# Mixture of experts over sorted blocks of 128 token rows in place of every expert over every token

### Which function is being tuned?

```python
E, K = (NUM_EXPERTS, EXPERTS_PER_TOK)        # 8, 2
scores = jnp.einsum('btd,de->bte', x, router_w).astype(jnp.float32)
routing_weights, routing_idx = jax.lax.top_k(jax.nn.softmax(scores, axis=-1), K)
routing_weights = (routing_weights / jnp.sum(routing_weights, axis=-1, keepdims=True)).astype(x.dtype)
...
gate = jnp.einsum('bted,edf->btef', dispatched, gate_proj)
up = jnp.einsum('bted,edf->btef', dispatched, up_proj)
act = jax.nn.silu(gate) * up
expert_out = jnp.einsum('btef,efd->bted', act, down_proj)
return jnp.einsum('bted,bte->btd', expert_out, combine_weights)
```

### What does the change do?

Only `experts`, its constants and the two DRAM buffers it needs are changed. The tokens are sorted by expert. DVE counts, with the help of 32 small matmuls on PE (`positions`), where each of a token's two copies goes: `slot`, a row of the DRAM buffer `xd`, in which each expert has a region. PE turns the tokens back into rows (`token_rows`, 16 tiles of 8 transposes of 128x128), ACT and DVE copy them to `rows`, and POOL scatters each tile twice with an indirect DMA of 128 rows of 2 KB. SP fills the ends of the regions with zeros. DVE also makes a table of blocks: `own_r`, the first row of each, and `own_e`, its expert. 39 blocks of 128 rows are always run, for 4096 copies and at most 7 blocks of padding.

For each block SP reads its row from the table and loads it (256 KB). PE turns it (`turn`, 8 transposes), ACT copies it out (`turned`), PE reads the expert's number and runs `gate_up`: 48 matmuls, weights stationary, the block's 128 tokens streaming, gate and up of both halves in one PSUM bank. ACT takes the tanh, DVE multiplies twice, ACT rounds to the high part, DVE forms the low part, all over 256 columns. `down` runs 6 matmuls with 512 columns, ACT copies the result out (`out_copy`), and SP stores the block in the DRAM buffer `od`. After the last block POOL gathers both rows of each token from `od` (32 indirect DMAs), DVE adds them to `x` with the two weights (32 operations), and SP stores 16 tiles. The down weights are now split by ACT and DVE. The blocks are written out, without loops.

```diff
+TOK = B * S
+NT = TOK // P
+REGION = TOK + P
+SPARE = E - 1
+F = FC * P
+NBLK = TOK * TOPK // P + SPARE
+MOE_CONST = 3 * P + 2 * E + NT + E * E + 2 * NBLK
...
+        NX = 3
+        xblk = yl[:, 0:NX * RW].rearrange("p (n r) -> p n r", n=NX)
+        yt = yl[:, NX * RW:(NX + 2) * RW].rearrange("p (n w k t) -> p n w k t", n=2, w=2, k=DC)
+        outs = yh[:, 0:NX * RW].rearrange("p (n r) -> p n r", n=NX).bitcast(F32)
+        th, ga, hf = (yh[:, (NX + n) * RW:(NX + n + 1) * RW].bitcast(F32).rearrange("p (n f) -> p n f", n=2) for n in range(3))
+        hid = yh[:, (NX + 3) * RW:(NX + 4) * RW].rearrange("p (n w f) -> p n w f", n=2, w=2)
+        acc = dst
...
+        gu = [psum(f"gu{i}", [P, FC, 2, P]) for i in range(2)]
+        dp = [psum(f"dp{i}", [P, 512]) for i in range(2)]
...
-            with sp.Fori(0, NG) as g:
-                for tt in range(TT):
-                    sp.dma_start(acc[:, tt], x1_dram[g * 2 + tt // 2][:, tt % 2]).then_inc(acc_in, 16)
-                for tt in range(TT):
-                    sp.wait_ge(folded, (g * E + E) * TT + tt + 1)
-                    sp.dma_start(out[g * 2 + tt // 2][:, tt % 2], acc[:, tt]).then_inc(stored, 16)
-                sp.wait_ge(stored, (g * TT + TT) * 16)
-                sp.sem_inc(halt, 1)
...
+            sp.wait_ge(sent, 2 * NT * 16)
+
+            def load(i):
+                row = sp.value_load(own_r[0:1, i:i + 1], min_val=0, max_val=E * REGION + (SPARE - 1) * P)
+                if i >= NX:
+                    sp.wait_ge(t_mm, i - NX + 1)
+                sp.dma_start(xblk[:, i % NX], xd[bass.ds(row, P), :]).then_inc(x_in[i % NX], 16)
+
+            for i in range(NX - 1):
+                load(i)
+            sp.wait_ge(d_lo, HC)
+            for t in range(NT):
+                sp.dma_start(acc[:, t], x1_dram[t // 2][:, t % 2]).then_inc(acc_in, 16)
+            for i in range(NBLK):
+                if i + NX - 1 < NBLK:
+                    load(i + NX - 1)
+                sp.wait_ge(d_ok, i + 1)
+                sp.dma_start(od[i * P:(i + 1) * P, :], outs[:, i % NX]).then_inc(o_out[i % NX], 16)
+            for t in range(NT):
+                sp.wait_ge(sum2, t + 1)
+                sp.dma_start(out[t // 2][:, t % 2], acc[:, t]).then_inc(stored, 16)
+            sp.wait_ge(stored, NT * 16)
...
+            pool.wait_ge(slot_ok, 1)
+            pool.sem_inc(halt, 1)
+            for t in range(NT):
+                wait_rows(pool, t)
+                for k in range(2):
+                    pool.indirect_dma_start(xd[:, :], bass.IndirectOffsetOnAxis(slot[:, k, t:t + 1], 0), rows[:, t], None).then_inc(sent, 16)
+            pool.wait_ge(home_ok, 1)
+            pool.sem_inc(halt, 1)
+            for n in range(NX):
+                pool.wait_ge(o_out[n], 16 * len(range(n, NBLK, NX)))
                 pool.sem_inc(halt, 1)
-                pool.tensor_tensor(WD[:, bass.ds(n, 1), 1], w, WD[:, bass.ds(n, 1), 0], ALU.subtract).then_inc(d_lo, 1)
-
-            for k, (first, last) in enumerate(((0, FIRST), (FIRST, HC))):
-                pool.wait_ge(in_d[k], 16)
-                pool.tensor_scalar_mul(dst[:, first:last], dst[:, first:last], WS).then_inc(d_scaled, 1)
-                pool.wait_ge(d_scaled, k + 1)
-                pool.sem_inc(halt, 1)
-                with pool.Fori(first, last) as n:
-                    split_down(n)
+            for t in range(NT):
+                for k in range(2):
+                    pool.indirect_dma_start(got[:, t, k], None, od[:, :],
+                                            bass.IndirectOffsetOnAxis(home[:, k, t:t + 1], 0)).then_inc(got_in[t // 2], 16)
...
+            for t in range(NT // 2):
+                token_rows(t)
+            positions()
+            for t in range(NT // 2, NT):
+                token_rows(t)
+
+            def turn(i):
+                if i >= 2:
+                    pe.wait_ge(t_ok, i - 1)
+                pe.wait_ge(x_in[i % NX], 16 * (i // NX + 1))
+                for n in range(2 * DC):
+                    last = pe.transpose(tp[i % 2][:, n * P:(n + 1) * P], xblk[:, i % NX, n * P:(n + 1) * P], mats[:, 0])
+                last.then_inc(t_mm, 1)
+
+            def gate_up(i):
+                e = pe.value_load(own_e[0:1, i:i + 1], min_val=0, max_val=E - 1)
+                pe.wait_ge(t_ok, i + 1)
+                if i >= 2:
+                    pe.wait_ge(hf_ok, i - 1)
+                for fc in range(FC):
+                    for which in range(2):
+                        n = 0
+                        for xp, wp in ((0, 0), (0, 1), (1, 0)):
+                            for q in range(DC):
+                                last = pe.matmul(gu[i % 2][:, fc, which, :], WU[:, bass.ds(e * FC + fc, 1), which, wp, q, :], yt[:, i % 2, xp, q, :],
+                                                 start=(n == 0), stop=(n == 3 * DC - 1))
+                                n += 1
+                last.then_inc(g_mm, 1)
+                return e
+
+            def down(i, e):
+                pe.wait_ge(lo_ok, i + 1)
+                if i >= 2:
+                    pe.wait_ge(d_ok, i - 1)
+                n = 0
+                for fc in range(FC):
+                    for xp, wp in ((0, 0), (0, 1), (1, 0)):
+                        last = pe.matmul(dp[i % 2][:, :], hid[:, i % 2, xp, fc * P:(fc + 1) * P], WE[:, bass.ds(e * FC + fc, 1), wp, :],
+                                         start=(n == 0), stop=(n == 3 * FC - 1))
+                        n += 1
+                last.then_inc(d_mm, 1)
+
+            pe.wait_ge(table_ok, 2)
+            turn(0)
+            turn(1)
+            e = gate_up(0)
+            pe.wait_ge(d_lo, HC)
+            for i in range(NBLK):
+                if i + 1 < NBLK:
+                    nxt = gate_up(i + 1)
+                if i + 2 < NBLK:
+                    turn(i + 2)
+                down(i, e)
+                e = nxt
...
-            with act.Fori(0, NG) as g:
-                with act.Fori(0, E) as e:
-                    for fc in range(FC):
-                        gate_tanh(g, e, fc)
...
+            def turned(i):
+                act.wait_ge(t_mm, i + 1)
+                if i >= 2:
+                    act.wait_ge(g_mm, i - 1)
+                act.activation(yt[:, i % 2].rearrange("p w k t -> p (w k t)"), tp[i % 2][:, :], ACT.Copy).then_inc(t_ok, 1)
+
+            def gate_tanh(i):
+                act.wait_ge(g_mm, i + 1)
+                if i >= 2:
+                    act.wait_ge(ga_ok, i - 1)
+                act.activation(th[:, i % 2].rearrange("p (f n) -> p f n", f=FC), gu[i % 2][:, :, 0, :], ACT.Tanh, scale=0.5 / WS).then_inc(th_ok, 1)
+
+            def high(i):
+                act.wait_ge(hf_ok, i + 1)
+                if i >= 2:
+                    act.wait_ge(d_mm, i - 1)
+                act.activation(hid[:, i % 2, 0], hf[:, i % 2], ACT.Copy).then_inc(hi_ok, 1)
+
+            def out_copy(i):
+                act.wait_ge(d_mm, i + 1)
+                if i >= NX:
+                    act.wait_ge(o_out[i % NX], 16 * (i // NX))
+                act.activation(outs[:, i % NX], dp[i % 2][:, :], ACT.Copy).then_inc(d_ok, 1)
+
+            turned(0)
+            turned(1)
+            gate_tanh(0)
+            high(0)
+            for i in range(NBLK):
+                if i + 2 < NBLK:
+                    turned(i + 2)
+                if i + 1 < NBLK:
+                    gate_tanh(i + 1)
+                    high(i + 1)
+                out_copy(i)
...
+            def gated(i):
+                dve.wait_ge(th_ok, i + 1)
+                dve.scalar_tensor_tensor(ga[:, i % 2].rearrange("p (f n) -> p f n", f=FC), th[:, i % 2].rearrange("p (f n) -> p f n", f=FC), 1.0,
+                                         gu[i % 2][:, :, 0, :], ALU.add, ALU.mult).then_inc(ga_ok, 1)
+                dve.wait_ge(ga_ok, i + 1)
+                if i >= 2:
+                    dve.wait_ge(hi_ok, i - 1)
+                dve.scalar_tensor_tensor(hf[:, i % 2].rearrange("p (f n) -> p f n", f=FC), ga[:, i % 2].rearrange("p (f n) -> p f n", f=FC),
+                                         0.5 / (WS * WS), gu[i % 2][:, :, 1, :], ALU.mult, ALU.mult).then_inc(hf_ok, 1)
+                dve.wait_ge(hi_ok, i + 1)
+                if i >= 2:
+                    dve.wait_ge(d_mm, i - 1)
+                dve.tensor_tensor(hid[:, i % 2, 1], hf[:, i % 2], hid[:, i % 2, 0], ALU.subtract).then_inc(lo_ok, 1)
+
+            gated(0)
+            for i in range(NBLK):
+                if i + 1 < NBLK:
+                    gated(i + 1)
+            dve.wait_ge(acc_in, NT * 16)
+            for t in range(NT):
+                dve.wait_ge(got_in[t // 2], 16 * 4)
+                dve.scalar_tensor_tensor(acc[:, t], got[:, t, 0], wt[:, 0, t:t + 1], acc[:, t], ALU.mult, ALU.add).then_inc(sum1, 1)
+                dve.wait_ge(sum1, t + 1)
+                dve.scalar_tensor_tensor(acc[:, t], got[:, t, 1], wt[:, 1, t:t + 1], acc[:, t], ALU.mult, ALU.add).then_inc(sum2, 1)
...
```

(71 more changed lines are left out.)

253 lines of the change are left out of this document (120 added, 133 removed).

### What did one profiled run look like?

The page is one execution under the profiler, slowest core; times in us unless marked ns, Lnnn a source line. Parts: engine busy times, 40 slices in busy tenths (PEclk is TensorE's granted clock), DMA queues, the critical chain, the costliest instruction groups (busy, mean ns, idle before and its releaser), DMA issues. The chain is left out here.

```text
span 3403.6 us, 128007 instructions
## 1 busy us (share of the span) xinstructions
PE 2702.1 (79%) x41104; PEld 1867.1 (55%) x41104; DVE 2621.4 (77%) x12682; ACT 1136.9 (33%) x3078; POOL 1361.7 (40%) x4206
## 2 busy tenths in 40 slices
PE   3377777777777777777777779988889995999999
PEld 2256566666555555555555546655556664444444
DVE  8888888888888888888888457788887877544444
ACT  2332222222222222222222247777776763000000
POOL 6745555555555555555555223323333325100000
PEclk9989988899999999999999875578885557999999
DMA  4100000000000000000000240111111011000000
GB/s 175 39 5 9 4 10 10 10 4 9 10 10 4 9 10 10 4 10 10 10 4 10 100 137 23 32 42 38 34 42 37 18 30 63 0 25 12 12 25 12
DMA packets 44052, 90.18 MB, mean 26 GB/s; under 512 B 7168, under 2 KB 23808, under 8 KB 41600
## 3 DMA queue, kind: packets, MB, share of 16 engines
q1 hardware_dynamic: 36336, 63.11, 5.8%
q10 hardware_dynamic: 4752, 10.49, 0.8%
q0 software_dynamic: 2304, 8.39, 0.8%
HBM read 65.18 MB, written 16.78 MB: 24 GB/s over the span
## 5 line engine op out<-in xcount | busy, mean ns | idle before, releaser
L225 PE MATMUL rest<-Tl,CW 128*128 128x32 f16 x16384 | 583.6, 179 | 489.6 <-DVE Tl L474 488.4
L225 PEld LDWEIGHTS rest<-Tl,CW 128*128 128x128 f16 x16384 | 489.8, 97 | 702.6 <-DVE Tl L474 693.5
L1060 PE MATMUL Tps<-idS,Pr 128*128 128x128 f32 x2048 | 425.7, 376 | 47.3 <-ACT Pr L1110 39.4
L1140 DVE CUSTOM_DVE_ANT_0 negL<-Lps,negC 128x512 f32<-128x512 f32 x512 | 342.2, 686 | 151.7 <-PE Lps L1050 134.8
L1060 PEld LDWEIGHTS Tps<-idS,Pr 128*128 128x128 f32 x2048 | 338.5, 194 | 164.4 <-DVE PT L1160 99.1
L644 POOL TENSOR_TENSOR G<-X,Dr 128x32 f32<-128x32 f32 x1024 | 268.6, 262 | 373.0 <-DVE X L479 299.0
L344 ACT ACTIVATE Tf<-X 128x32 f32<-128x32 f32 x768 | 176.1, 229 | 659.5 <-DVE X L554 658.2
L1117 ACT ACTIVATE PT<-Tps 128x512 f16<-128x512 f32 x512 | 300.1, 595 | 221.1 <-PE Tps L1060 220.5
L1110 ACT ACTIVATE Pr<-negL,nM 128x512 f32<-128x512 f32 x512 | 362.2, 720 | 20.3 <-DVE nM L1140 16.9
L1160 DVE TENSOR_TENSOR PT<-Tps,PT 128x512 f16<-128x512 f32 x512 | 348.2, 681 | 14.7 <-ACT PT L1117 10.0
L214 PE MATMUL main<-Th,CW 128*128 128x32 f16 x8224 | 250.9, 178 | 57.7 <-ACT Th L349 17.8
(11 more groups left out here) (135 smaller groups left out, 5056.4 us busy)
## 6 DMA issues: line engine op xcount, KB each, us to landing
stage<-w_up SPq DMA_DIRECT2D x8, 1024.0 KB, 4.8
qk<-qkp ACTq DMA_DIRECT2D x32, 256.0 KB, 2.4
QR<-qk SPq DMA_DIRECT2D x128, 64.0 KB, 2.2
KR<-qk SPq DMA_DIRECT2D x128, 64.0 KB, 2.4
wstage<-moe_up POOLq DMA_DIRECT2D x16, 512.0 KB, 6.3
W2m<-w_down SPq DMA_DIRECT2D x1, 4096.0 KB, 13.5
stage<-x_tb SPq DMA_DIRECT2D x16, 256.0 KB, 2.7
x<-stage SPq DMA_DIRECT2D x16, 256.0 KB, 2.6
```

The costliest lines, as they stand in the source:

```text
L225: last = pe.matmul(rest[:, m], CW[:, 0, k, m * P:(m + 1) * P], Tl[:, k:k + 1, :].to_broadcast([P, REP, B]), start=(m == 0 and k == 0), sto ...
L1060: last = pe.transpose(Tps[kc][:, qt * P:(qt + 1) * P], Pr[:, h % 2, qt, kc * P:(kc + 1) * P], idS[:])
L1140: dve.tensor_tensor_reduce(out=negL[:, qt, :], in0=Lps[qt % 2][:, :], in1=negC[:], scale=1.0, scalar=3.0e38, op0=ALU.add, op1=ALU.min, acc ...
```

### What were the times without the change?

| | us |
|---|---|
| median of three executions | 3412.77 |
| lowest, highest | 3406.76, 3414.52 |
| span of the profiled execution, first to last instruction | 3403.6 |
| experts stage in that span, 2851.2 to 3403.6 | 552.4 |
| busy in the whole span: PE, DVE, POOL, ACT | 2702.1, 2621.4, 1361.7, 1136.9 |

### What was predicted before the run?

PE's 497.7 us of expert matmuls bound the kernel. Head to 2931.5, 36 turns of 8.7 us to 3244.7, last block to 3258.3 and tail of 48.4 gave span 3306.7, 96.9 less; 3412.8 - 96.9 gives 3316 us, range 3214 to 3400.

### What happened to the run time?

The edit saved 4.1% of the run time.

The changed kernel takes 3279.5 us (median of 4 runs, 3251.5 to 3283.0), the kernel before 3409.8 in the runs beside it (median of 4, 3390.3 to 3414.5). The ratio is 0.959, with a 95% interval of 0.953 to 0.964. The profiled execution has a span of 3281.3 us and a time of 3282.95; the span before was 3403.6, so the two traces differ by 122.3 us.

A forecast was written before the change was run, and what follows sets the result against it.

The forecast's parts named there:

- What had to go: Experts stage: 32 steps of 72 matmuls, 497.7 us on PE, and the 26.7 us wait at its start disappear.
- The head: Ahead of the blocks: routing, 32 scatters and first loads were to put the first turn of the loop at 2931.5 us.
- The value of 1.3 us for an indirect DMA: POOL's time for each of 64 scatters and gathers, taken as about twice the plain issue; bounds 0.85 and 6.3 us.
- The loop: In the blocks, a cycle through PE, ACT, DVE and SP's store and load sets 8.7 us per block; chance 0.46.
- TENSOR_LOAD: Register read of a block's row or expert number, taken as 0.8 us, the middle between 0.05 and 1.6.
- PE's stream: PE's instructions in a block need 6.1 us, 4.5 of it 36 address steps of 0.124 us.
- The rival that this stream decides: In the blocks, PE's 6.4 us per block sets the pace, 83 us less, 3233 us; chance 0.18.
- The tail: Behind the blocks: 32 gathers of 1.3 us, landing 2.7, two sums of 0.75 and 2.6 to the end, 48.4 us.
- the 3233, 3362 and 3377 of three rivals: Times if PE's stream decides (chance 0.18), DVE and POOL take turns (0.14), or the loop is longer (0.11).
- The signs named ahead: Trace features listed beforehand: blocks 8.7 us apart, PE busy near half, clock under 0.9, gathers from 3258 us, among others.
- DVE and POOL in turns: In head and tail, DVE operations hold up POOL's DMA descriptors, adding 22 and 24 us, 3362 us; chance 0.14.

The follow-up runs named there:

- e2_fixed_rows: Changed kernel with SP taking each block's row from a constant instead of reading the table; 3280.2 us median, period 7.29 us, experts stage 408.2 us.
- e1_load_first: Changed kernel with SP issuing the load of block i+3 ahead of the store of block i; 3196.8 us median, ratio 0.933 to the kernel before.
- e8_both: As e1_load_first, plus PE turning block i+2 ahead of gate_up of i+1 and a gather semaphore per token tile; 3217.5 us median, ratio 0.941.
- e4_fixed_weights: As e1_load_first, with PE taking each block's expert number from a constant, so no address steps; 3175.5 us median, period 4.54 us.
- e9_tight: Changed kernel with 14 more gapless DVE split operations under POOL's scatters; the 32 scatters took 41.2 us in one run.
- e7_dve: Changed kernel with two more DVE operations per down-weight split under POOL's scatters, each after a wait; the 32 scatters took 43.1 us in one run.

### Why was the prediction right, and where it was off?

**What had to go.** The 32 steps of 72 matmuls, 497.7 us, went as summed, and with them the 26.7 us at the stage's start: POOL's and DVE's 15.7 us operations are gone.

**The head.** Forecast and trace, in us: places known 2871, 2869.3 (the end of DVE's last conversion; POOL's first scatter starts at 2870.3); scatters through 2912.6, 2912.3; first load landed 2917.7, first transposes 2917.5; first turn of the loop 2931.5, 2932.2. SP's queue at this point:

```profile
2914.86 1.49 SPq L1302 DMA_DIRECT2D YL<-xd  x2
2916.39 8.48 SPq L1308 DMA_DIRECT2D moe_dst<-x  x16
2925.63 0.34 SPq L1302 DMA_DIRECT2D YL<-xd  x1
```

The 16 loads of `x` stand between the loads of blocks 1 and 2, as forecast, 8.48 us for 8.8. The value of 1.3 us for an indirect DMA, taken as twice the plain issue, was right to 0.04 us. That was luck: no row gave it, its bounds were 0.85 and 6.3, and 64 of them stand in the open, so that each 0.1 us off would have been 6.4 us in the time.

**The loop.** The mechanism was right, the size was not: 7.85 us in place of 8.7, over 36 turns 30.7 us of the 36.5. In the block shown, from the turn to the store 3.81 us where the sum had 4.55: the turn went at the high clock level, 0.61 for 0.8; the hop to ACT was 0.03 for 0.2; the tanh started 0.1 before the copy's end, and the copy of the result 0.1 before the end of the rounding. These make most of the 0.74 between the two. From the store to the load 1.08 where the sum had 1.45. There the issue of the store was 0.33 us for 0.5, and the **TENSOR_LOAD** was mis-sized: 0.275 us on SP, not 0.8. The middle between 0.05 and 1.6 was no estimate, only a middle; the landing was right, 2.8 with its hop. The Trainium skill, page DMA: Bandwidth & Descriptors, section Latency and other measured facts, gives about 0.6 us as the floor of such a load. The instruction itself is shorter here; with its register steps, the 0.56 us that e2_fixed_rows took out of each turn, it comes near that. By the page's value the sum would have been 7 us better. The mean is 0.14 above the block shown, since 6 of the 36 turns took 0.6 to 1.8 us longer than the middle one of 7.69: in five the load landed later, in one SP came from store to load in 1.68 us. From turn to store all but two took 3.81 us. Why those six were longer is open.

**PE's stream.** The address steps are 0.124 us apart, as read from the earlier trace rows; gate_up took 4.65 us for 4.4, for four of the 31 gaps between steps are 0.15 to 0.30 us long. The rival that this stream decides was rightly second: the order on SP keeps it from deciding, and one position in that order, in e1_load_first, makes it decide, at 6.22 us for the 6.4 that the rival had. The forecast's own sum of 6.1 us for PE's stream, beside 6.14 in e8_both, is luck in part: the read of the expert's number took 0.30 us on PE and not 0.8, but the matmuls of 128 columns that need no step had been taken at the 0.027 us that the earlier trace rows shows for 32 columns, while the eight transposes stand 0.056 apart (0.61 us in all).

**The tail.** Last store landed 3258.3, in the trace 3228.5, 29.8 less, all from the blocks: behind turn 38 it took 13.7 us for 13.6. Then 52.8 us in place of 48.4. The first sum behind the last gather:

```profile
3275.82 0.75 DVE L1587 SCALAR_TENSOR_TENSOR moe_dst<-WU,moe_wt,moe_dst 128x512 f32<-128x512 f32 x1 [4.59 <-DMA WU<-od,moe_home]
```

POOL issued its last gather from 3270.1 to 3271.3 us. The step that failed is the landing and what follows it: the last gather landed 4.6 us after POOL was through with it and not 2.7; DVE waits for pairs of tiles, so four sums and not two, 1.5 us more, stand behind the last landing; and the gathers took 42.8 us for 41.6. Gathers and stores together moved 237 GB/s there, which may be why the landing was late; no run shows it.

The sum for head, turns, last block and tail: 0.7 - 30.7 + 0.1 + 4.4 gives, but for rounding, -25.4 us, which is 3281.3 less 3306.7. Of the 36.5 by which the forecast was too high, 8.0 more lie between the medians (130.3 apart) and the profiled executions (122.3 apart), and 3.0 in the median before, which was 3412.8 when the forecast was made. Attention alone moves a run by more than these. So the term that was mis-sized is the turn of the loop, 7.85 us for 8.7. The range of 3214 to 3400 also held the 3233, 3362 and 3377 of three rivals, so the time alone would not have told the loop from them; the waits for the load and the experiments did.

**The signs named ahead.** Right: ACT's copies and SP's store and load alternate, PE's transposes wait for the load, address steps 0.124 apart, POOL's DMAs at 1.3, first turn near 2932. Wrong: blocks 8.7 us apart (7.85), gathers from 3258 us (3228), a clock under 0.9 and PE busy near half. In the window of the blocks PE is busy 81% of the time and the clock is 0.96. A gate_up that is held up by its address steps counts as busy from end to end, 4.65 us where e4_fixed_weights has 2.84 for the same matmuls, and PE's idle time was 1.5 us in each block and not over 2.

**DVE and POOL in turns** did not come. The Trainium skill, page SBUF — State Buffer, section Who interferes with whom, has a DMA issued from POOL stand still while a DVE operation of certain kinds keeps the shared port. The trace does not show that for the kinds of this kernel: beside DVE's sums a gather took up to 1.39 us in place of 0.95, about 3 us in all, and in e9_tight DVE's operations were 0.06 us longer beside a scatter's start. The earlier trace rows and the earlier trace rows, two compute operations, said nothing on a DMA.

### What carries over to other kernels?

Sum the loops, not only the engines. Here no engine is full in the changed kernel; a loop through four queues set the period, and moving one load ahead of one store, at no cost, gave back about half as much again as the whole change. Where a load and a store share a queue, issue the load first whenever its buffer is free.

Matmuls as short as these, 128 columns, go at the pace of the address steps when their addresses come from a register; count distinct weight addresses and not columns. And where the sum rests on an operation with no row, do not take the middle of a wide range without asking what each end would mean for the likeliest case.

### What did the runs show of the hardware that I had not expected?

**The same code in attention took from 876 to 951 us**, counted from 1945 us to the load of the router, in the nine traces of the changed kernel and the experiments. The windows of 2300 to 2500 us in e7_dve, and then in e9_tight (columns as above):

```profile
2300.00:2500.00 200.00, 164.10 (x1702) 114.98 (x1699) 171.04 (x455) 150.33 (x261) 66.50 (x131) 0.85 0.14 38
```

```profile
2300.00:2500.00 200.00, 193.10 (x1466) 127.45 (x1465) 152.09 (x396) 136.88 (x228) 56.89 (x113) 0.50 0.11 31
```

At a granted clock of 0.85 PE did 1702 matmuls in these 200 us, at 0.50 only 1466, 14% fewer, and was busier all the while. The kernel before had 0.68 over the whole stage, exactly as the changed kernel. Nothing in the edits touches this stage, and why the clock differs is open. So the whole time of this kernel carries some 2% that belong to no edit, and an effect of 20 us, as in e2_fixed_rows, can be read only in the stage itself.

**The register read** takes 0.275 us on SP and 0.30 on PE. **An indirect DMA of 128 rows** keeps POOL for 0.96 us in the median with rows of 2 KB out of SBUF and 0.95 with rows of 2 KB into it, and the next starts 0.30 us later.
